# Two halves of the array for the edge weights of a graph layer, with the second bias copied into the banks

**Trace summary.** How to read it: one execution, slowest core, us unless ns; L and a number is a source line. 1 busy time by engine, 2 the same in 40 slices (tenths; PEclk the granted TensorE clock), 3 DMA queues, 4 the chain that set the end, 5 groups by cost and what they waited for, 6 DMA issues and landing times. The chain is left out here.

```text
span 4568.5 us, 119713 instructions
## 1 busy us (share of the span) xinstructions
PE 3969.1 (87%) x25972; PEld 3164.7 (69%) x25973; DVE 3699.1 (81%) x8915; ACT 3030.3 (66%) x10036; POOL 2803.8 (61%) x2878
## 2 busy tenths in 40 slices
PE   1899999999997158999999999999999999377779
PEld 0566666666666038888888888888888888256665
DVE  7488888888884828999999999999999999655553
ACT  0377777777773027888888888888888888344441
POOL 0477777777760037777777777777777777054440
PEclk9899999999998579999999999999999999699995
DMA  1333333232321033333333333333333333165541
GB/s 45 107 72 72 72 71 70 69 70 68 70 58 43 8 95 100 107 108 108 108 108 106 108 109 107 108 106 108 108 108 107 106 109 102 57 181 154 151 129 35
DMA packets 492160, 425.43 MB, mean 93 GB/s; under 512 B 263588, under 2 KB 397903, under 8 KB 491727
## 3 DMA queue, kind: packets, MB, share of 16 engines
q0 software_dynamic: 119808, 204.63, 17.7%
q1 hardware_dynamic: 371342, 219.04, 16.8%
q10 hardware_dynamic: 832, 0.09, 0.0%
HBM read 330.98 MB, written 92.43 MB: 93 GB/s over the span
## 5 line engine op out<-in xcount | busy, mean ns | idle before, releaser
L664 POOL DMA_INDIRECT e_rows<-table,e_src x832 | 855.0, 1028 | 299.9 <-issue 205.2
L1025 POOL DMA_INDIRECT e_msg<-table_src,e_ends x832 | 854.6, 1027 | 282.7 <-issue 262.7
L1035 POOL DMA_INDIRECT e_far<-table_dst,e_ends x832 | 828.1, 995 | 253.5 <-issue 251.3
L1068 PE MATMUL psum<-ident,e_q 128*128 128x128 f32 (+1 forms) x4992 | 706.0, 278 | 118.7 <-ACT e_t L1185 88.4
L1185 ACT COPY e_t<-psum 128x512 f32<-128x512 f32 (+1 forms) x1248 | 688.8, 588 | 151.9 <-PE psum L1068 150.4
L1068 PEld LDWEIGHTS psum<-ident,e_q 128*128 128x128 f32 (+1 forms) x4992 | 553.9, 139 | 284.0 <-ACT e_t L1185 238.3
L711 PE MATMUL psum<-e_msg,e_sel 128*128 128x384 f32 x2048 | 704.5, 486 | 1.5 <-DVE agg L817 1.5
L711 PEld LDWEIGHTS psum<-e_msg,e_sel 128*128 128x128 f32 x2048 | 382.1, 190 | 208.3 <-DVE e_msg L809 2.7
L1548 PE MATMUL psum<-s_rhs,s_sel 128*128 x2048 | 354.0, 317 | 135.0 <-DVE s_sel L1596 47.4
L1548 PEld LDWEIGHTS psum<-s_rhs,s_sel 128*128 128x128 f32 x2048 | 292.7, 191 | 196.2 <-issue 196.2
L701 PE MATMUL psum<-e_fc,e_hid 65*128 65x192 f32 x2048 | 405.3, 341 | 0.0
(11 more groups left out here) (232 smaller groups left out, 9557.9 us busy)
## 6 DMA issues: line engine op xcount, KB each, us to landing
values<-e_outv SPq DMA_DIRECT2D x208, 320.0 KB
s_value<-values SPq DMA_DIRECT2D x208, 320.0 KB, 3.0
e_rows<-table,e_src POOLq DMA_INDIRECT x832
e_rbf<-in_ea_q SPq DMA_DIRECT2D x208, 64.0 KB
e_msg<-table_src,e_ends POOLq DMA_INDIRECT x832
e_far<-table_dst,e_ends POOLq DMA_INDIRECT x832
e_embed<-in_ea_h SPq DMA_DIRECT2D x256, 40.0 KB
e_y<-in_ea_g SPq DMA_DIRECT2D x208, 36.0 KB
```

Of the source, the lines that this page charges most:

```text
L664: pool.indirect_dma_start(out=rows[:, par, lane, :], out_offset=None, in_=k.table0[:, :], in_offset=bass.IndirectOffsetOnAxis(ap=src[:, pa ...
L1025: pool.indirect_dma_start(out=msg[:, par, lane, :], out_offset=None, in_=k.table_src[:, :], in_offset=bass.IndirectOffsetOnAxis(ap=ends[:, ...
L1035: pool.indirect_dma_start(out=far[:, slot, lane, :], out_offset=None, in_=k.table_dst[:, :], in_offset=bass.IndirectOffsetOnAxis(ap=ends[: ...
L1068: ins = pe.transpose(turn_ps[bank][0:m, lane * P:(lane + 1) * P], src[:, lane, lo:lo + m], k.ident[:, :])
```

**Timings so far.**

| | us |
|---|---|
| median of three runs | 4574.16 |
| the profiled execution's own time | 4570.3 |
| its span | 4568.5 |
| TensorE busy in the whole span | 3969.1 (87%) |
| VectorE, ScalarE, GpSimd busy in the whole span | 3699.1, 3030.3, 2803.8 |
| TensorE busy between 1100 and 1200 us | 100.00 of 100, at a granted clock of 1.00 |
| VectorE, ScalarE, GpSimd in the same stretch | 83.74, 73.08, 75.02 |

**Task.**

```python
w = silu(edge_embed @ fc_w1 + fc_b1) @ fc_w2 + fc_b2      # (E, 8) -> 64 -> 192
xs_e, xv_e = xs[src], xv[src]                             # rows of nodes, gathered
m0_a = w_ss * xs_e * sh0[:, None]
m1_a = (w_sv * xs_e)[:, :, None] * sh1[:, None, :]
m1_b = w_vs[:, :, None] * xv_e * sh0[:, None, None]
m0_b = w_vv * einsum('emc,ec->em', xv_e, sh1) / sqrt(3)
agg = segment_sum(concat(m0_a, m0_b, m1_a, m1_b), dst)    # edges are sorted by dst
```

**Patch.** The hidden layer now comes from one matmul: its weights are a matrix of 16 by 128 with the same block of 8 by 64 twice on the diagonal, and lanes 2 and 3 lie in rows 8 to 15 of the input. The hidden values of lanes 0 and 1 are then in partitions 0 to 63, and those of lanes 2 and 3 in partitions 64 to 127. The second layer has its weights in both halves, and its four matmuls take turns between the halves, each half writing a bank of its own. The row of ones is gone; ScalarE copies the second bias into the banks and the matmuls add to it. GpSimd copies the row numbers of the next four groups two groups earlier, and the row of column numbers that VectorE compares with moves to PSUM. The diff without declarations and the host's layout:

```diff
+    hid_ps, iota_ps = k.bank(6)[:, 0:2 * P], k.bank(7)[:, 0:P]
 ...
+                sp.wait_ge(s_fc1, 1)
+                for q in range(2):
+                    half = slice(q * HID, (q + 1) * HID)
+                    sp.dma_start(fc1[q * NB0:(q + 1) * NB0, half], a["L0_gnn_fc_w1"]).then_inc(s_weights, 16)
+                    sp.dma_start(b1[half, :], a["L0_gnn_fc_b1"].rearrange("(n a) -> n a", a=1)).then_inc(s_weights, 16)
+                    sp.dma_start(fc2[half, :], a["L0_gnn_fc_w2"]).then_inc(s_weights, 16)
 ...
                     if par % H == 0:
-                        for q in range(par, par + H):
-                            k.wait(pool, s_gather[q], left(i, q, R, LANES))
-                        pool.tensor_copy(src[:, par:par + H, :], src_all[:, bass.ds(g, H), :]).then_inc(s_src, 1)
-                        k.wait(pool, s_src, i // H + (par // H + 1) if isinstance(i, int) else (i + par + H) >> 2)
+                        k.wait(pool, s_src, i // H + (par // H + 2) if isinstance(i, int) else (i + par + 2 * H) >> 2)
                     for lane in range(LANES):
                         pool.indirect_dma_start(
 ...
+                        if par % H == H - 2 and lane == LANES - 1:
+                            n = (par + 2) % R
+                            for q in range(n, n + H):
+                                k.wait(pool, s_gather[q], left(i + (par + 2 - n), q, R, LANES))
+                            pool.tensor_copy(src[:, n:n + H, :], src_all[:, bass.ds(g + 2, H), :]).then_inc(s_src, 1)
 ...
                     wait(pe, s_hidS, i + par)
-                    for q in range(2):
-                        r = slice(32 * q, 32 * q + NB0)
-                        ins = pe.matmul(hid_ps[:, q, :], fc1[r, :], embed[r, par, :], start=True, stop=True)
-                    ins.then_inc(s_hid, 1)
+                    pe.matmul(hid_ps, fc1[:, :], embed[:, par, :], start=True, stop=True).then_inc(s_hid, 1)
 ...
                     pe.wait_ge(s_hidS, i + (par + 1))
-                    wait(pe, s_vec, (i + (par - 1)) * NV)
-                    for lane in range(LANES):
-                        ins = pe.matmul(w_ps[par % 2][:, lane, 0:WN0], hid[:, par % 2, lane * P:(lane + 1) * P], fc2[:, :],
-                                        start=True, stop=True)
+                    pe.wait_ge(s_bias, i + (par + 1))
+                    for l in range(2):
+                        for q in range(2):
+                            half = slice(q * HID, (q + 1) * HID)
+                            ins = pe.matmul(w_ps[par % 2][:, 2 * q + l, 0:WN0], hid[half, par % 2, l * P:(l + 1) * P], fc2[half, :],
+                                            start=False, stop=True, skip_group_check=True)
                     ins.then_inc(s_wps, 1)
 ...
-                    act.activation(hid[0:HID, par % 2, :].rearrange("p (b n) -> p b n", b=2), hid_ps[:, :, :],
-                                   ACT.Silu, bias=b1[:, 0:1]).then_inc(s_hidS, 1)
+                    act.activation(hid[:, par % 2, :], hid_ps, ACT.Silu, bias=b1[:, 0:1]).then_inc(s_hidS, 1)
+
+                def bias(i, par):
+                    wait(act, s_vec, (i + (par - 1)) * NV)
+                    act.copy(w_ps[par % 2][:, :, 0:WN0],
+                             bc(b2[:, :].rearrange("p (a n) -> p a n", a=1), [P, LANES, WN0])).then_inc(s_bias, 1)
 ...
                         if live(j, q, STEPS):
                             far_lanes(j, q)
+                        j, q = back(i, par, 1, U)
+                        if live(j, q, STEPS):
+                            bias(j, q)
                         if live(i, par, STEPS):
                             silu(i, par)
 ...
+                dve.tensor_copy(iota_ps, k.iota[:, :]).then_inc(s_iota, 1)
 ...
-                                                  bc(k.iota[:, :].rearrange("p (a n) -> p a n", a=1), [P, LANES, P]),
+                                                  bc(iota_ps.rearrange("p (a n) -> p a n", a=1), [P, LANES, P]),
```

More of the change, by code:

```diff
@@ L582, in edges0 @@
     nc, a = k.nc, k.a
-    U, R, EH = 8, 8, 40
+    U, R, EH = 8, 8, 2 * NB0
     with ExitStack() as ctx:
         sb = lambda name, shape, dt=F32: k.sb("e0_" + name, shape, dt, ctx)
-        fc1, b1 = sb("fc1", [EH, HID]), sb("b1", [HID, 1])
-        fc2 = sb("fc2", [HID + 1, WN0])
-        src_all = sb("src_all", [P, GROUPS, LANES], I32)
+        fc1, b1 = sb("fc1", [EH, 2 * HID]), sb("b1", [2 * HID, 1])
+        fc2, b2 = sb("fc2", [2 * HID, WN0]), sb("b2", [P, WN0])
+        src_all = sb("src_all", [P, GROUPS + R // 2, LANES], I32)
         src = sb("src", [P, R, LANES], I32)
@@ L595, in edges0 @@
         embed = sb("embed", [EH, U, 2 * P])
-        hid = sb("hid", [HID + 1, 2, GE])
+        hid = sb("hid", [2 * HID, 2, 2 * P])
         x0 = sb("x0", [P, 2, LANES, D])
@@ L601, in edges0 @@
         msg = sb("msg", [P, 2, LANES, AGG0])
-        names = ["weights", "ones", "hid", "hidS", "wps", "vec", "agg", "acc", "x0", "far", "src_all", "src", "rows", "ends"]
-        (s_weights, s_ones, s_hid, s_hidS, s_wps, s_vec, s_agg, s_acc, s_x0, s_far, s_src_all, s_src,
+        names = ["weights", "fc1", "cleared", "bias", "iota", "hid", "hidS", "wps", "vec", "agg", "acc", "x0", "far", "src_all", "src", "rows", "ends"]
+        (s_weights, s_fc1, s_cleared, s_bias, s_iota, s_hid, s_hidS, s_wps, s_vec, s_agg, s_acc, s_x0, s_far, s_src_all, s_src,
          s_rows, s_ends) = [k.sem("e0_" + n) for n in names]
@@ L607, in edges0 @@
         s_embed = [k.sem(f"e0_embed{q}") for q in range(U)]
-        hid_ps = k.psum[0:HID, :].rearrange("p (b n) -> p b n", n=512)[:, 6:8, 0:2 * P]
+        hid_ps, iota_ps = k.bank(6)[:, 0:2 * P], k.bank(7)[:, 0:P]
         w_ps = [k.bank(q, 2).rearrange("p (l n) -> p l n", l=LANES) for q in (0, 2)]
@@ L617, in _ @@
             def _(sp):
[L618 to L623, removed]
+                sp.dma_start(src_all[:, 0:GROUPS, :], a["src_p"].rearrange("p (g l) -> p g l", l=LANES)).then_inc(s_src_all, 16)
+                sp.wait_ge(s_fc1, 1)
[4 more added lines that the diff above has]
+                    sp.dma_start(fc2[half, :], a["L0_gnn_fc_w2"]).then_inc(s_weights, 16)
+                sp.dma_start(b2[:, :], a["L0_gnn_fc_b2"].rearrange("(a n) -> a n", a=1).to_broadcast([P, WN0])).then_inc(s_weights, 16)
                 def load(i, par, g):
                     k.wait(sp, s_hid, i + (par - U + 1))
-                    sp.dma_start(embed[:, par, :], a["ea8_h"][bass.ds(g * EH, EH), :]).then_inc(s_embed[par], 16)
+                    sp.dma_start(embed[:, par, :], a["ea8_b"][bass.ds(g * EH, EH), :]).then_inc(s_embed[par], 16)
                     k.wait(sp, s_vec, (i + (par - U + 1)) * NV)
@@ L647, in _ @@
             def _(pool):
-                pool.memset(hid[HID:HID + 1, :, :], 1.0).then_inc(s_ones, 1)
-                pool.wait_ge(s_ones, 1)
+                pool.memset(fc1[:, :], 0.0).then_inc(s_fc1, 1)
+                H = R // 2
+                pool.memset(src_all[:, GROUPS:GROUPS + H, :], 0).then_inc(s_src, 1)
+                pool.wait_ge(s_src, 1)
                 pool.wait_ge(s_src_all, 16)
-                H = R // 2
+                pool.tensor_copy(src[:, 0:H, :], src_all[:, 0:H, :]).then_inc(s_src, 1)
                 def gather(i, par, ends):
@@ L723, in step @@
                         sums(j, q)
-                pe.wait_ge(s_weights, 80)
-                pe.wait_ge(s_ones, 1)
+                pe.wait_ge(s_weights, 112)
+                for q in range(2):
+                    for lane in range(LANES):
+                        ins = pe.matmul(w_ps[q][:, lane, 0:WN0], k.ident[:, :], fc2[:, :], start=(lane % 2 == 0), stop=True,
+                                        skip_group_check=True)
+                ins.then_inc(s_cleared, 1)
                 sweep(pe, STEPS, step, 3, unroll=U)
@@ L730, in _ @@
             def _(act):
-                act.wait_ge(s_weights, 80)
+                act.wait_ge(s_weights, 112)
+                act.wait_ge(s_cleared, 1)
                 def silu(i, par):
@@ L774, in _ @@
             def _(dve):
+                dve.tensor_copy(iota_ps, k.iota[:, :]).then_inc(s_iota, 1)
+                dve.wait_ge(s_iota, 1)
                 def messages(i, par, g):
@@ L1745 @@
     quads = lambda x: x.reshape(GROUPS, P, 2, 2, NB1).transpose(0, 2, 3, 4, 1).reshape(GROUPS, 2, 2 * NB1, P)
-    halves = lambda x: _np.pad(lay(x.reshape(GROUPS, P, 2, 2, -1).transpose(0, 2, 4, 3, 1)).reshape(GROUPS, 2, -1, 2 * P),
-                               ((0, 0), (0, 0), (0, 24), (0, 0))).reshape(GROUPS, 64, 2 * P)[:, 0:40].reshape(-1, 2 * P)
+    halves = lambda x: x.reshape(GROUPS, P, 2, 2, -1).transpose(0, 2, 4, 3, 1).reshape(-1, 2 * P)
     arrays = {
@@ L1760 @@
                                    rows["edge_attr_4"][:, [3, 1, 2] * HEADS].reshape(-1, LANES * HEADS * 3)], axis=1),
-        "ea8_h": halves(rows["edge_attr_8"]),
+        "ea8_b": lay(halves(rows["edge_attr_8"])),
```

**Forecast.** ScalarE was to bound layer 0's edge stage at 4.41 us a step (4.18 work plus 0.23 register loads) against 4.65: 0.24 us over 256 steps, 61 us, giving 4515 us, 8 times in 10 between 4470 and 4560.

**After the run.** The edit cost 0.68% of the run time.

The changed kernel took 4607.06 us (median of four runs, 4605.38 to 4608.86) against 4574.9 us of the kernel before: ratio 1.0068, 95% interval 1.0051 to 1.0086. In a second comparison, with eleven runs of it, it took 4597.52 us against 4574.39: ratio 1.0044, interval 1.0030 to 1.0058.

A forecast was written before the change was run, and what follows sets the result against it.

The forecast's parts named there:

- TensorE sets the pace before: Layer 0's edge stage, steady part: a step lasts 4.65 us, set by TensorE, which has no idle time there.
- The two halves run side by side: TensorE, edge stage: lanes in two halves of 64 rows run together, second layer 0.8 us instead of 1.57, first 0.5.
- TensorE falls to 3.9 us a step and no longer sets the end: Edge stage: with both layers shorter, TensorE's step falls to about 3.9 us and ScalarE sets the end instead.
- ScalarE becomes the limit with 4.18 us of work: Edge stage, per step: 3.58 us now, SiLU down to about 0.48, new copy about 0.8 less overlap, making 4.18.
- The row reads cost ScalarE 0.23 us a step: Edge stage loop: ScalarE's 1.8 us standstill once per eight steps, read as register loads, adds 0.23 a step, giving 4.41.
- GpSimd stays just under the limit: Edge stage: gathers and issue take 1,060 us, 4.14 us a step; with row numbers copied ahead, just under ScalarE.
- The way to the other side: Bias copy waits for VectorE's messages, ScalarE stands 0.4 us every step: step 4.8 us, kernel 4,612 us; slower given 0.12.
- The rest of the kernel was taken as fixed: Whole kernel: the edge stage's 61 us gain counted as all on the path, as the stages follow one another.

**Why the prediction was wrong.**

The forecast was 4515 us, a gain of 61. The kernel became 23 to 32 us slower. The edge stage was to end 61 us earlier and ended 9 to 13 us later; the rest, 17 to 23 us, is the second node phase, whose longer time stays unexplained. The main cause of the missing gain is a read of registers on ScalarE that had been hidden before. Once in eight steps ScalarE reads eight row numbers, 1.75 us. With the bias copy in ScalarE's order, TensorE's second layer has to wait for it: TensorE stands 1.92 us, its clock falls to half, and the loop turn loses 3.5 us, about 112 us over 32 turns. That ate up the gain: the undisturbed step became 0.40 us shorter, 102 us over 256 steps. With the reads taken away (ScalarE multiplies a fixed tile instead of the gathered rows) and every copy of the bias kept, the kernel took 4495.95 us against 4580.48 of the kernel before, and its edge stage ended 105 us earlier than with the change.

- **TensorE sets the pace before.** Right: 100 us busy of 100, and a step of 4.65 us.
- **The two halves run side by side.** Right. The second layer takes 0.92 us of busy time instead of 1.57, 0.85 from its start to that of the sums.
- **TensorE falls to 3.9 us a step and no longer sets the end.** Wrong. The undisturbed step is 0.63 + 0.85 + 2.78 = 4.26 us from start to start (4.25 in its neighbours), and without the row reads TensorE is at work 398.8 of 400 us in such steps. The terms forecast, 2.75 for the sums, 0.8 for the second layer and 0.5 for the first, add up to 4.05 before overlaps. The traces have 2.85, 0.92 and 0.69 us of busy time, with 0.2 of overlap: the first layer, one matmul instead of two, did not get shorter (0.65 before).
- **ScalarE becomes the limit with 4.18 us of work.** The sizes held, the limit did not: SiLU over 256 columns took 473 ns (forecast 480), the copy 798 (forecast 800), and the four groups add up to (129.8 + 117.2 + 67.8 + 40.2) / 85 = 4.18 us. That sum has the overlaps of neighbours still in it; ScalarE was busy 330.7 / 85 = 3.9 us a step. Either way it stays below TensorE's 4.25.
- **The row reads cost ScalarE 0.23 us a step.** This is the step that failed, and it turned the gain into a loss. The forecast spread a pause over eight steps as if only ScalarE's total counted; it cost 3.5 / 8 = 0.44 us a step, and on TensorE. The pause is one delay of 2 us, against about 0.37 us in which ScalarE otherwise waits for TensorE in a step, and it stands right ahead of work that TensorE now needs. Before, ScalarE owed TensorE only the SiLU, a step ahead; the same pause of 1.8 us cost nothing, as TensorE had no idle time between 900 and 1300 us.
- **The clock was left out of the sum.** Of the 3.5 us a turn, 1.5 come after the wait, with a granted clock of 0.50. With the pause filled with nine useless matmuls the clock stayed at 1.00 and the kernel took 4544.47 us against 4580.48 before the change; the edge stage ended 35 us earlier than with the change alone. The Trainium skill, in "TensorE: Matmul & The Clock Gate", section "HAM oscillation — how this bites in real kernels", describes the same pattern for waits on transfers: each wait throttles TensorE again and the next tile starts cold. Here the trace agrees, with a wait on ScalarE of 1.92 us.
- **GpSimd stays just under the limit.** It never came to set the end. Copying the row numbers ahead took 41 us of its waits away, while its waits for VectorE's last message grew by 86.
- **The way to the other side** was ScalarE standing 0.4 us for VectorE in every step, 4,612 us. The time came near by chance, as the mechanism did not occur: the wait fell once in eight steps, on TensorE, and the copy without the row reads did no harm.
- **The rest of the kernel was taken as fixed.** It was not. The edge stage and its start account for 8.6 to 12.6 us in the two traces of the change. Another 16.6 to 22.7 us are the second node phase, untouched, in which TensorE stayed at half clock for some 40 and 56 us instead of 7. Why is open. The waits in the edge stage are not needed for it: with the row reads taken away the granted clock was 1.00 in the edge stage, and the one run with a trace still had some 62 us at half clock in that phase. The kernel before has longer runs too: 9 of 42 lie above 4590 us, and their mean granted clock is 0.945 to 0.948, where the other 33 have 0.949 to 0.953. All fifteen runs of the change lay above 4591. With the start of that phase alone moved by 8.4 us in the kernel before, four of ten runs lay above 4598; with the whole execution moved by as much, none of ten. The phase's share in runs without a trace is read from their total and mean clock only.

**What to carry to other kernels.**

A pause that comes once in a loop turn is free only as long as nobody waits for what follows it in that engine's order. Before a new duty is put on an engine, look at its register reads at the loop's edge, and compare the whole pause with the slack ahead of the consumer, not its share per step. A wait of 1.92 us on TensorE cost another 1.5 us here, so such a wait has to be priced with the matmuls at half clock behind it, and stage boundaries of two traces should be compared before a difference is put down to the stage that was changed. What suggests itself, to have ScalarE copy the bias ahead of the products or read the row numbers at another place, was not run.

**What the runs showed of the hardware that was not expected.**

- Reading eight row numbers into registers took 1.75 us (median) on ScalarE, but 0.60 us for eight on VectorE in the same trace. On ScalarE two took 0.49 us at the stage's end and six 0.97 at its start; on VectorE two took 0.55, so there the number read hardly mattered. The Trainium skill, "Runtime: NRT & Kernel Launch", section "Instruction fetch mechanics", puts register loads, which that page takes from HBM, at about 200 ns a register. Here the numbers lie in SBUF: ScalarE's 1754 / 8 = 219 ns comes near that figure, VectorE's 598 / 8 = 75 does not.
- The same matmuls after the same idle time of 118 us ran at half clock for 7 us in the kernel before, about 40 and 56 in two executions of the change and 62 with the row reads taken away; in the last three TensorE was busy throughout.
- More work on TensorE made the kernel 53 to 63 us quicker than the change without it (4544.47 against 4597.52 and 4607.06); 35 us of it had been gained when the next stage began, and 16 to 22 lie in the second node phase.
